# One core: a six-layer local-attention network on an in-order TensorE, its half-products joined and its orders rewritten

## The chip, the cores and the metric

The kernel runs on one NeuronCore of a Trainium2 chip. Its engines are TensorE (PE, with its weight loads shown as PEld), VectorE (DVE), ScalarE (ACT), GpSimd (POOL) and SyncE (SP), which issues the transfers. Each engine takes its instructions in the order in which the program lists them, and waits on semaphores. The metric is the device time of one execution in microseconds (us), lower is better. The kernel before was timed three times: 1816.58, 1816.97 and 1825.89 us, median 1816.97 us.

## The reference

All arithmetic is float32. An input of 4 batches x 512 positions x 128 channels is normalised and goes through two blocks; each is `x + s * silu(ffn(xn))`. The first block holds a retention layer (4 heads, head width 32, chunks of 64) and beside it a six-layer network, which takes nearly all the time:

```python
for i in range(DEPTH):                                   # DEPTH = 6
    x = attn_layer(shift_tokens(x), Wqkv[i], ...) + x    # 16 heads of 64, windows of 32
    x = ffn_layer(shift_tokens(x), ...) + x              # gated GELU, inner width 341

def attn_layer(x, Wqkv, qs, ksc, Wo):
    q, k, v = jnp.split(x @ Wqkv, 3, -1)                 # 128 -> 3 x 1024
    q, k = l2norm(q) * qs, l2norm(k) * ksc               # per head, then the rotary turn
    q = q * cos * scale + rotate_half(q) * sin * scale
    k = k * cos / scale + rotate_half(k) * sin / scale
    sim = bq @ bk2.T * 8                                 # 32 queries x (32 before + 32 own) keys
    attn = softmax(where(mask, -max, sim))
    return (attn @ bv2).reshape(b, n, 1024) @ Wo         # 1024 -> 128

def ffn_layer(x, ...):
    xn = layernorm(x) * g + bln
    a, gate = jnp.split(xn @ W1 + b1, 2, -1)             # 341 each
    return a * gelu(gate) @ W2 + b2
```

The second block (a causal attention and a mixture of experts) follows at the end of the program and is not touched.

## The kernel before

`build_network` works in tiles of 128 positions. A round is one batch in one layer (24 rounds), with 4 tiles, so there are 96 tiles. The program is a software pipeline written out by hand: stage g issues on each engine the parts of several tiles at once. On TensorE, stage g holds

- for tile g: `project_k`, `project_q`, `project_v` (each two products of 512 columns),
- for tile g-1: `transpose_qk` in four quarters (3 and 2 are k, 1 and 0 are q; four transposes each), and `scores` in two halves,
- for tile g-2: `transpose_p` in two halves,
- for tile g-3: `attend` in two halves.

Scores and attend are made of small products on parts of the array (64 rows by 32 or 64 columns); everything else uses all 128 rows and columns. One product in float32 appears in the trace as two records, one transpose as one.

Beside these, the stage's place in its round decides what else it holds, and it is named by that here. The **up stage** (g % 4 = 0) has the three steps of `ffn_up`, each a gate and a linear product (L668, L670). The **down stage** (1) has `ffn_down` (L677). The **out stage** (2) has the output projection in two halves of 256 columns (L650). The **centre stage** (3) has the layer norm's two products, xc (L655) and var (L659).

PSUM has eight banks: `qk_ps` (q in banks 0 and 1, k in 2 and 3), `sc_ps` (scores, then attend's output) and `ring`, two banks that all other products fill in turn. `bank_free` gives the semaphore that says that the ring's fill before last has been read; TensorE waits for it before it fills the bank again. Of readers, ScalarE copies v (L800), the transposes of q and k (`copy_qkT`, L793), those of p (`copy_pT`, L804) and attend's output (`copy_o`, L774); it also squares q and k (L811), takes exponentials (L784), GELU (L846, with a table load ahead and one behind) and the logarithm and root of the norms (`inverse_norms`, L819 to L825). VectorE does `row_max` (L942, L944, L953), `rotate` (L977, L981), `sum_squares` (L991), `row_sum` (L960, L965), `ffn_norm` (L1004, L1009), `ffn_gated` (L1015), `add_ffn` (L1022) and `add_attention` (L999). GpSimd does `add_terms` (L501), the Newton step of the norms, `scale_qk` (L492) and `scale_p` (L509). So a tile's chain is: project, square and rotate, norms, scale, transpose, copy, scores, row maximum, exponential, row sum, scale, transpose, copy, attend, copy, output projection.

The retention layer runs ahead of the network, 4 tiles long. Its `scores(t, k)` (L1262) multiply 32-row slices, one head per slice of rows; k = 0 is "low" (heads 0 and 1), k = 1 is "high" (heads 2 and 3), and the two heads of a call write to different banks.

## Time and profile before

| | us |
|---|---|
| median of three runs | 1816.97 |
| the profiled execution, whole | 1819.96 |
| its span in the profile | 1818.0 |
| TensorE busy | 1751.7 (96% of the span) |
| VectorE busy | 1452.8 (80%) |
| GpSimd busy | 1188.7 (65%) |
| ScalarE busy | 1161.2 (64%) |

The retention layer takes the first 99 us or so, the network's stages run from there to about 1718 us, and the second block ends the program. Of the 40 slices of the page, TensorE shows nine tenths busy in all but the first and a few at both ends. The granted clock is full from 81 us on, apart from a few short stretches; over the whole program its mean is 0.989. A row of the timeline is: start us, length us, engine, line, operation, tiles, shapes, how many records are merged in it, and in brackets the idle time before it and what ended that. The length of a matrix product includes the time in which its end still drains, so the distance between the starts of two rows is what the first one costs the engine.

### The profile page before, as it was taken

The numbers are of one execution on the slowest core, as the hardware profiler recorded it, in microseconds if no ns is written. First come the engines' busy times: TensorE is split into PE (matmuls) and PEld (weight loads), VectorE is DVE, ScalarE is ACT, GpSimd is POOL, SyncE is SP. The second block draws the span as 40 slices with busy tenths as digits, with TensorE's granted clock in tenths as the row PEclk, the third lists the DMA queues.
The fourth block names the chain that finished last, engine by engine and source line by source line (L and its number), as shares of the span: only waits on it lengthen the run. The fifth ranks groups of instructions, "written<-read, shape, count | busy, mean of one in ns | idle before, by whom it ended". The sixth has DMA issues, their size and how long they took to land. (4 is left out here: it accounts for less than half of the span.)

```text
span 1818.0 us, 70685 instructions
## 1 busy us (share of the span) xinstructions
PE 1751.7 (96%) x30348; PEld 1135.8 (62%) x30348; DVE 1452.8 (80%) x1677; ACT 1161.2 (64%) x2031; POOL 1188.7 (65%) x1285
## 2 busy tenths in 40 slices
PE   7988999999999999999999999999999999998888
PEld 6855665665666666566566566656666656655566
DVE  6588788888788878987778978878887788786585
ACT  4356667657666765765666766766776676575644
POOL 1059678787677777767767877777876777785000
PEclk8999999999999999999999999999999999999999
DMA  4023222323222332223323223223223222222031
GB/s 151 1 50 77 59 72 66 93 66 80 74 67 68 95 78 71 72 57 84 81 67 84 68 57 99 69 71 80 69 59 103 68 70 73 72 64 55 29 71 47
DMA packets 87669, 128.94 MB, mean 71 GB/s; under 512 B 26776, under 2 KB 32800, under 8 KB 87360
## 3 DMA queue, kind: packets, MB, share of 16 engines
q1 hardware_dynamic: 87360, 124.43, 26.6%
q8 instruction: 242, 3.96, 1.0%
q14 instruction: 67, 0.55, 0.1%
HBM read 25.70 MB, written 1.11 MB: 15 GB/s over the span
## 5 line engine op out<-in xcount | busy, mean ns | idle before, releaser
L501 POOL TENSOR_TENSOR lent<-t,lent 128x1024 f32<-128x1024 f32 x192 | 455.2, 2371 | 362.0 <-DVE lent L981 362.0
L492 POOL TENSOR_TENSOR lent<-lent,rn 128x512 f32<-128x512 f32 x384 | 398.9, 1071 | 13.8
L635 PEld LDWEIGHTS sc_ps<-shared,v_win 64*64 64x64 f32 x12288 | 196.6, 134 | 145.0 <-issue 143.6
L811 ACT ACTIVATE sq<-qk_ps 128x1024 f32<-128x1024 f32 x192 | 196.2, 1022 | 93.2 <-PE qk_ps L569 93.1
L584 PEld LDWEIGHTS ring<-ident,lent 128*128 128x128 f32 x1536 | 175.9, 140 | 117.7 <-issue 75.9
L584 PE MATMUL ring<-ident,lent 128*128 128x128 f32 x1536 | 241.3, 280 | 5.6 <-POOL lent L492 4.1
L509 POOL TENSOR_TENSOR shared<-shared,rden 128x512 f32<-128x512 f32 x192 | 196.4, 1044 | 72.2 <-DVE rden L965 72.2
L804 ACT COPY shared<-ring 128x512 f32<-128x512 f32 x190 | 110.0, 579 | 192.4 <-PE ring L619 191.5
L981 DVE TENSOR_TENSOR lent<-qk_ps,rot 128x1024 f32<-128x1024 f32 x192 | 232.6, 1211 | 0.0
L991 DVE TENSOR_REDUCE sums<-sq 128x16 f32<-128x1024 f32 x192 | 231.8, 1208 | 0.0
L977 DVE TENSOR_TENSOR t<-qk_ps,rot 128x1024 f32<-128x1024 f32 x192 | 229.2, 1194 | 1.3 <-ACT sq L811 1.2
L635 PE MATMUL sc_ps<-shared,v_win 64*64 64x32 f32 x12288 | 217.8, 220 | 1.2 <-ACT shared L804 1.1
L576 PE MATMUL ring<-wqkv,state 128*128 128x512 f32 x384 | 196.9, 594 | 0.0
L559 PE MATMUL qk_ps<-wqkv,state 128*128 128x512 f32 x384 | 196.5, 594 | 0.2 <-DVE shared L1565 0.2
L602 PEld LDWEIGHTS sc_ps<-kT,qT 64*32 64x32 f32 x12288 | 137.0, 105 | 88.9 <-issue 83.3
L602 PE MATMUL sc_ps<-kT,qT 64*32 64x64 f32 x12288 | 166.7, 224 | 22.8 <-issue 17.6
L942 DVE TENSOR_TENSOR sc_ps<-sc_ps,mask_f 128x1024 f32<-128x1024 f32 x96 | 118.3, 1232 | 85.0 <-PE sc_ps L602 84.2
L569 PE MATMUL qk_ps<-wqkv,state 128*128 128x512 f32 x384 | 181.5, 595 | 0.5 <-issue 0.5
L650 PE MATMUL ring<-shared,wo 128*128 128x256 f32 x768 | 173.8, 379 | 1.2 <-ACT shared L774 1.2
L774 ACT COPY shared<-sc_ps 128x512 f32<-128x512 f32 x192 | 113.0, 589 | 68.8 <-PE sc_ps L635 68.8
L650 PEld LDWEIGHTS ring<-shared,wo 128*128 128x128 f32 x768 | 142.2, 190 | 19.1 <-ACT shared L774 1.3
L999 DVE TENSOR_TENSOR xa<-ring,state 64x256 f32<-64x256 f32 x96 | 40.6, 423 | 128.7 <-PE ring L650 127.0
(222 smaller groups left out, 2736.4 us busy)
## 6 DMA issues: line engine op xcount, KB each, us to landing
v_win<-v_tok SPq DMA_DIRECT2D x1488, 64.0 KB, 2.0
wqkv<-in_w_qkv SPq DMA_DIRECT2D x18, 512.0 KB, 3.7
spread<-gate_rows SPq DMA_DIRECT2D x32, 128.0 KB, 3.6
wo<-in_w_o SPq DMA_DIRECT2D x6, 512.0 KB, 3.9
w<-in_w SPq DMA_DIRECT2D x6, 341.0 KB, 3.3
w<-in_w SPq DMA_DIRECT2D x6, 192.0 KB, 3.0
r_xtok<-in_x SPq DMA_DIRECT2D x4, 256.0 KB, 3.7
out_x<-xo SPq DMA_DIRECT2D x4, 256.0 KB, 2.3
```

Source lines behind the costliest of these rows:

```text
L492: nc.gpsimd.tensor_tensor(by_head(quarter(qkn, f)), by_head(quarter(qkn, f)), rn[:, 8 * f:8 * (f + 1)].unsqueeze(2).to_broadcast([P, 8, DH ...
L501: nc.gpsimd.tensor_tensor(half(qkn, k), half(t1, k), half(t2, k), ALU.add).then_inc((q_added, k_added)[k], 1)
L509: nc.gpsimd.tensor_tensor(by_head(quarter(pn, f)), by_head(quarter(pe_, f)), rden[:, 8 * f:8 * (f + 1)].unsqueeze(2).to_broadcast([P, 8, D ...
L559: nc.tensor.matmul(qk_ps[:, f, :], tile_of(g), quarter(wqkv, f), start=True, stop=True).then_inc(q_full, 1)
L576: nc.tensor.matmul(ring_bank("v", g, f), tile_of(g), quarter(wqkv, 4 + f), start=True, stop=True).then_inc(v_full, 1)
L584: ins = nc.tensor.transpose(to[:, n * P:(n + 1) * P], qkn[:, c * P:(c + 1) * P], ident[:, :])
L602: ins = nc.tensor.matmul(sc_ps[WIN * q:WIN * (q + 1), par, 64 * pair:64 * (pair + 1)], qT[64 * par:64 * (par + 1), pair, WIN * q:WIN * (q ...
L635: ins = nc.tensor.matmul(sc_ps[64 * par:64 * (par + 1), part, P * pair + WIN * q:P * pair + WIN * (q + 1)], v_win[64 * part:64 * (part + 1 ...
L650: ins = nc.tensor.matmul(to[:, 0:2 * P], wo[:, c, :], oT[:, c, 2 * P * f:2 * P * (f + 1)], start=(c == 0), stop=(c == PAIRS - 1))
L977: nc.vector.tensor_tensor(by_head(half(t1, k)), by_head(of), rot[:, l % 2, 2 * k, s:s + 1, :].to_broadcast([P, HEADS, DH]), ALU.mult).then ...
L981: nc.vector.tensor_tensor(half(t2, k).rearrange("p (h s d) -> p h s d", s=2, d=DH // 2), swapped, rot[:, l % 2, 2 * k + 1, s:s + 1, :].to_ ...
L991: nc.vector.tensor_reduce(sums[:, HEADS * k:HEADS * (k + 1)], by_head(half(sq, k)), AX.X, ALU.add).then_inc(sums_ready, 1)
```

## The change

All of it is in `build_network`, except the last item.

- Attend's two halves stand next to each other, and so do the scores' two halves; before, other work stood between them.
- The output projection of a round is one product of 512 columns per pair of heads, but for the last round, where it stays in two parts. `add_attention` becomes one pair of additions of 512 columns.
- The fills var, w2, wo (output projection), xc and the second and third steps of `ffn_up` leave the ring while 0 < g < 96. They go to k's two PSUM banks, once k of tile g has been squared and rotated (`k_sq`, `k_rot`); the next `project_k` waits until the lent bank has been read.
- The order of TensorE, ScalarE and VectorE within a stage is rewritten; the rows below show it. On GpSimd, only the last stage differs.
- Retention's scores take the two heads of a call in turn (batch outside, head inside).

TensorE, the down stage of a round before. In it, `qk_ps` with L569 is k, with L559 q; `ring` with L576 is v, with L584 a transpose of q or k, with L619 one of p; L635 is attend, L602 the scores:

```order
L569 MATMUL qk_ps<-wqkv,state 128x512 x2
L576 MATMUL ring<-wqkv,state 128x512
L584 MATMUL ring<-ident,lent 128x128 x4
L559 MATMUL qk_ps<-wqkv,state 128x512
L584 MATMUL ring<-ident,lent 128x128 x4
L559 MATMUL qk_ps<-wqkv,state 128x512
L635 MATMUL sc_ps<-shared,v_win 64x32 x32
L584 MATMUL ring<-ident,lent 128x128 x4
L576 MATMUL ring<-wqkv,state 128x512
L635 MATMUL sc_ps<-shared,v_win 64x32 x32
L584 MATMUL ring<-ident,lent 128x128 x4
L677 MATMUL ring<-gel,w 128x512 x3
```

The same stage now (L584 is k, L591 v, L572 q, L599 a transpose of q or k, L647 attend, L688 `ffn_down`):

```order
L584 MATMUL qk_ps<-wqkv,state 128x512 x2
L591 MATMUL ring<-wqkv,state 128x512
L572 MATMUL qk_ps<-wqkv,state 128x512
L599 MATMUL ring<-ident,lent 128x128 x4
L572 MATMUL qk_ps<-wqkv,state 128x512
L599 MATMUL ring<-ident,lent 128x128 x4
L591 MATMUL ring<-wqkv,state 128x512
L599 MATMUL ring<-ident,lent 128x128 x4
L647 MATMUL sc_ps<-shared,v_win 64x32 x64
L599 MATMUL ring<-ident,lent 128x128 x4
L688 MATMUL qk_ps<-gel,w 128x512 x3
```

Attend is one block, each projection moved ahead by one place, v's second half directly before transpose 1, and `ffn_down` writes to k's bank.

TensorE, the second part of the out stage before, from the last transpose of q on (L650 is the output projection):

```order
L584 MATMUL ring<-ident,lent 128x128 x4
L650 MATMUL ring<-shared,wo 128x256 x8
L602 MATMUL sc_ps<-kT,qT 32x64 x32
L619 MATMUL ring<-ident,shared 128x128 x4
L650 MATMUL ring<-shared,wo 128x256 x8
L602 MATMUL sc_ps<-kT,qT 32x64 x32
L619 MATMUL ring<-ident,shared 128x128 x4
```

The same now (L631 is a transpose of p, L663 the output projection, L617 the scores):

```order
L599 MATMUL ring<-ident,lent 128x128 x4
L631 MATMUL ring<-ident,shared 128x128 x4
L663 MATMUL qk_ps<-shared,wo 128x512 x8
L617 MATMUL sc_ps<-kT,qT 32x64 x64
L631 MATMUL ring<-ident,shared 128x128 x4
```

The first transpose of p has moved from behind half of the output projection and half of the scores to directly behind the last transpose of q.

ScalarE, the end of the up stage before (L846 GELU, L804 `copy_pT`, L819 to L825 the norms):

```order
L846 ACTIVATE gel<-ring,col 85x512
L899 ACT_TABLE_LOAD
L819 ACTIVATE raised<-sums,low_col 128x32
L821 ACTIVATE lnss<-raised,low_col 128x32
L825 ACTIVATE rs<-lnss 128x32
L804 COPY shared<-ring 128x512 x2
```

The same now:

```order
L847 ACTIVATE gel<-qk_ps,col 85x512
L897 ACT_TABLE_LOAD
L805 COPY shared<-ring 128x512
L820 ACTIVATE raised<-sums,low_col 128x32
L822 ACTIVATE lnss<-raised,low_col 128x32
L826 ACTIVATE rs<-lnss 128x32
L805 COPY shared<-ring 128x512
```

One copy of p's transposes now stands ahead of the norms. On VectorE, `ffn_gated(up, 2)` stands ahead of `sum_squares(g, 0)` now, and `sum_squares(g, 1)` ahead of `ffn_gated(up, 0)`; `add_attention` stands once, at the head of the centre stage.

The diff, cut to its core:

```diff
-        def first_half_of(g):
-            r = round_at(g, 2, 1)
-            return LAST if g == TILE_COUNT + 1 else r if r != LAST else None
+        def out_parts(r):
+            return 2 if r == LAST else 1
...
+        def lends(g):
+            return 0 < g < TILE_COUNT
...
+        in_k = {f: g for f, g in all_fills if lends(g) and (f[0] in ("var", "w2", "wo", "xc") or f[0] in ("gate", "lin") and f[2] in (1, 2,))}
+        of_ring = [f for f, g in all_fills if f not in in_k]
+        of_k = [f for f, g in all_fills if f in in_k]
+        place = {f: n for fills in (of_ring, of_k) for n, f in enumerate(fills)}
+        lent = {(in_k[f], place[f] % 2): f for f in of_k}
...
+            return qk_ps[:, 2 + place[fill] % 2, :] if fill in in_k else ring[:, place[fill] % 2, :]
...
+            n = place[fill] - 2
+            if fill in in_k:
+                if n >= 0 and in_k[of_k[n]] == in_k[fill]:
+                    return [emptied(of_k[n])]
+                return [(k_sq, in_k[fill] + 1), (k_rot, 2 * (in_k[fill] + 1))]
+            return [emptied(of_ring[n])] if n >= 0 else []
...
+                if (g - 1, f) in lent:
+                    pe.wait_ge(*emptied(lent[g - 1, f]))
                 nc.tensor.matmul(qk_ps[:, 2 + f, :], tile_of(g), quarter(wqkv, 2 + f), start=True, stop=True).then_inc(k_full, 1)
...
-                pe.wait_ge(oT_copied, 2 * (TILES * r + 2 * (f + 1)))
+                pe.wait_ge(oT_copied, 2 * (TILES * r + n * (f + 1) // P))
                 to = ring_bank("wo", r, f)
                 for c in range(PAIRS):
-                    ins = nc.tensor.matmul(to[:, 0:2 * P], wo[:, c, :], oT[:, c, 2 * P * f:2 * P * (f + 1)], start=(c == 0), stop=(c == PAIRS - 1))
+                    ins = nc.tensor.matmul(to[:, 0:n], wo[:, c, :], oT[:, c, n * f:n * (f + 1)], start=(c == 0), stop=(c == PAIRS - 1))
...
+                    attend(g - 3, 0)
                     attend(g - 3, 1)
...
                     scores(g - 1, 0)
-                if tile_there(g - 2) and centre is None:
-                    transpose_p(g - 2, 0)
-                if out_1 is not None:
-                    output_projection(out_1, 1)
-                if tile_there(g - 1):
                     scores(g - 1, 1)
...
-                for h in (2 * k, 2 * k + 1):
-                    rows = slice(RK * h, RK * (h + 1))
-                    for b in range(B):
+                for b in range(B):
+                    for h in (2 * k, 2 * k + 1):
+                        rows = slice(RK * h, RK * (h + 1))
```

## Rows read from the trace of the kernel before

**Rows 1.** The page, part 1: each engine's busy time, share of the span and instructions.
```profile
PE 1751.7 (96%) x30348; PEld 1135.8 (62%) x30348; DVE 1452.8 (80%) x1677; ACT 1161.2 (64%) x2031; POOL 1188.7 (65%) x1285
```

**Rows 2.** Timeline of PE, one down stage: start, length, line, tiles, records.
```profile
756.35 1.88 PE L569 MATMUL qk_ps<-wqkv,state 128*128 128x512 f32 x4
758.07 1.02 PE L576 MATMUL ring<-wqkv,state 128*128 128x512 f32 x2
758.93 0.60 PE L584 MATMUL ring<-ident,lent 128*128 128x128 f32 x4
759.37 1.02 PE L559 MATMUL qk_ps<-wqkv,state 128*128 128x512 f32 x2
...
760.66 1.02 PE L559 MATMUL qk_ps<-wqkv,state 128*128 128x512 f32 x2
761.62 1.13 PE L635 MATMUL sc_ps<-shared,v_win 64*64 64x32 f32 x64
762.68 0.66 PE L584 MATMUL ring<-ident,lent 128*128 128x128 f32 x4
763.18 1.02 PE L576 MATMUL ring<-wqkv,state 128*128 128x512 f32 x2
...
768.36 0.86 PE L602 MATMUL sc_ps<-kT,qT 64*32 64x64 f32 x64
769.15 0.66 PE L619 MATMUL ring<-ident,shared 128*128 128x128 f32 x4
769.74 0.90 PE L602 MATMUL sc_ps<-kT,qT 64*32 64x64 f32 x64
...
771.06 1.88 PE L569 MATMUL qk_ps<-wqkv,state 128*128 128x512 f32 x4
```

**Rows 3.** Timeline of PE, a centre stage's joined scores, and the up stage's start.
```profile
736.03 1.56 PE L602 MATMUL sc_ps<-kT,qT 64*32 64x64 f32 x128
737.52 1.13 PE L659 MATMUL ring<-xsq,mean_w 128*128 128x512 f32 x2
...
738.96 1.88 PE L569 MATMUL qk_ps<-wqkv,state 128*128 128x512 f32 x4
```

**Rows 4.** Timeline of PE near the end: both halves of attend back to back.
```profile
1690.16 2.07 PE L635 MATMUL sc_ps<-shared,v_win 64*64 64x32 f32 x128
1692.16 1.09 PE L619 MATMUL qk_ps<-ident,shared 128*128 128x128 f32 x8
```

**Rows 5.** Timeline of PE, an out stage: half of the output projection.
```profile
715.55 3.62 PE L650 MATMUL ring<-shared,wo 128*128 128x256 f32 x16
719.10 0.86 PE L602 MATMUL sc_ps<-kT,qT 64*32 64x64 f32 x64
```

**Rows 6.** Timeline of DVE, an up stage: k's second rotation.
```profile
744.75 1.21 DVE L981 TENSOR_TENSOR lent<-qk_ps,rot 128x1024 f32<-128x1024 f32 x1
```

**Rows 7.** Timeline of ACT: a transpose's copy, and var's logarithm near the end.
```profile
763.38 0.59 ACT L793 COPY qT<-ring 128x512 f32<-128x512 f32 x1 [0.48 <-PE ring L584]
...
1666.15 0.69 ACT L837 ACTIVATE xsq<-ring,eps_col 128x512 f32<-128x512 f32 x1 [1.95 <-PE ring L659]
```

**Rows 8.** Timeline of PE: the transpose that waited for that logarithm.
```profile
1666.98 0.63 PE L584 MATMUL ring<-ident,lent 128*128 128x128 f32 x4 [0.43 <-ACT xsq L837]
```

**Rows 9.** Timeline of POOL, a down stage: scaling of q, k and p.
```profile
757.61 4.05 POOL L492 TENSOR_TENSOR lent<-lent,rn 128x512 f32<-128x512 f32 x4
...
764.79 2.04 POOL L509 TENSOR_TENSOR shared<-shared,rden 128x512 f32<-128x512 f32 x2 [0.17 <-DVE rden L965]
```

**Rows 10.** Timeline of ACT: start of the norms in the up stage.
```profile
755.01 0.32 ACT L819 ACTIVATE raised<-sums,low_col 128x32 f32<-128x32 f32 x1
```

**Rows 11.** Timeline of PE, retention: one call of scores, and two in a row.
```profile
60.03 1.68 PE L1262 MATMUL r_ring<-rT 32*128 32x128 f32 x16 [0.24 <-DVE at L1540]
...
83.12 2.79 PE L1262 MATMUL r_ring<-rT 32*128 32x128 f32 x32 [0.32 <-ACT rT L1416]
```

**Rows 12.** Line L1262: who waited for it (us, times).
```profile
  DVE at L1540: 10.6, 4
```

More of the change, by code:

```diff
@@ L381, in stage_fills @@
             fills += [(k, up, 0) for k in ("gate", "lin")] * (up is not None)
+            fills += [(k, up, 1) for k in ("gate", "lin")] * (up is not None)
+            fills += [("v", g, 1)] * tile_there(g)
             fills += [("t", g - 1, 1)] * tile_there(g - 1)
-            fills += [("v", g, 1)] * tile_there(g)
-            fills += [(k, up, 1) for k in ("gate", "lin")] * (up is not None)
+            if g == TILE_COUNT + 1:
+                fills += [("w2", down, 0), ("wo", LAST, 0)]
             fills += [("t", g - 1, 0)] * tile_there(g - 1)
-            fills += [("w2", down, 0)] * (down is not None)
@@ L387, in stage_fills @@
             fills += [("xc", centre, 0)] * (centre is not None)
             fills += [(k, up, 2) for k in ("gate", "lin")] * (up is not None)
-            fills += [("wo", out_0, 0)] * (out_0 is not None)
+            fills += [("w2", down, 0)] * (down is not None and g != TILE_COUNT + 1)
             fills += [("p", g - 2, 0)] * tile_there(g - 2)
-            fills += [("wo", out_1, 1)] * (out_1 is not None)
-            fills += [("var", spread, 0)] * (spread is not None)
+            if out is not None:
+                fills += [("wo", out, out_parts(out) - 1)]
@@ L393, in stage_fills @@
+            fills += [("var", centre, 0)] * (centre is not None)
             fills += [("p", g - 2, 1)] * tile_there(g - 2)
             return fills
-        all_fills = [f for g in range(STAGES) for f in stage_fills(g)]
-        p_home = [("p", TILE_COUNT - 1, f) for f in range(2)]
-        third_home = [("gate", LAST, 1), ("lin", LAST, 2)]
-        in_ring = [f for f in all_fills if f not in p_home and f not in third_home]
-        homes = {f: (ring[:, n % 2, :], in_ring[n - 2] if n >= 2 else None) for n, f in enumerate(in_ring)}
@@ L538, in ring_bank @@
             def ring_bank(*fill):
-                before = bank_free(*fill)
-                if before:
-                    pe.wait_ge(before[0], before[1])
+                for signal, n in bank_free(*fill):
+                    pe.wait_ge(signal, n)
                 return bank_of(*fill)
@@ L701, in _ @@
                 if tile_there(g):
-                    project_q(g, 1)
+                    project_q(g, 0)
                 if tile_there(g - 1):
                     transpose_qk(g - 1, 2)
+                if up is not None:
+                    ffn_up(up, 0)
+                    ffn_up(up, 1)
                 if g == 1:
@@ L707, in _ @@
                 if tile_there(g):
-                    project_q(g, 0)
+                    project_v(g, 1)
                 if g == 1:
                     tail.out_product(pe, 3)
-                if up is not None:
-                    ffn_up(up, 0)
-                if g == TILE_COUNT + 1:
-                    ffn_down(down)
-                    output_projection(out_0, 0)
-                if tile_there(g - 3):
-                    attend(g - 3, 0)
                 if tile_there(g - 1):
@@ L721, in _ @@
                     tail.out_product(pe, 1)
-                if tile_there(g):
-                    project_v(g, 1)
-                if up is not None:
-                    ffn_up(up, 1)
+                if g == TILE_COUNT + 1:
+                    ffn_down(down)
+                    output_projection(LAST, 0)
                 if tile_there(g - 3):
+                    attend(g - 3, 0)
                     attend(g - 3, 1)
@@ L729, in _ @@
                     transpose_qk(g - 1, 0)
-                if down is not None and g != TILE_COUNT + 1:
-                    ffn_down(down)
                 if centre is not None:
@@ L874, in _ @@
                     norm.silu(act, 0)
+                if g == 1:
+                    tail.copy_out(act, 3)
+                if tile_there(g - 1):
+                    copy_qkT(g - 1, 2)
                 if up is not None:
@@ L1033, in _ @@
                     norm.gated_x1(dve, 1)
-                if out_1 is not None:
-                    add_attention(out_1, 1)
+                if out is not None:
+                    add_attention(out, out_parts(out) - 1)
                 if g == TILE_COUNT + 3:
@@ L1057, in _ @@
                     ffn_gated(up, 1)
+                if g == 1:
+                    tail.add_out(dve, 3)
                 if tile_there(g):
```

144 lines of the change are left out of this document (66 added, 78 removed).

## The prediction

> **What bounds the kernel now.** I read the page first, then the timeline of TensorE through one whole round, then those of the three other engines beside it. The page shows TensorE busy for 96% of the span and VectorE, the next, for 80% [rows 1]. The timeline says more: within a round TensorE's rows follow each other with no idle time in brackets, in all four kinds of stage [rows 2, 3, 5]. So the network's 96 stages are set by what TensorE's queue costs, row start to row start. The other engines matter only where one of them would deliver later than TensorE asks. The change shall therefore be costed twice: what it takes from TensorE's queue, and which deliveries its new order asks for earlier than they come.
>
> **What the joins take away.** Distances between starts, all in the down stage [rows 2]. A projection of two products costs 1.72 us, a single one 0.86, a group of four transposes 0.44 (758.93 to 759.37). But q's second product ahead of attend costs 0.96 (760.66 to 761.62), and the transposes behind attend 0.50 (762.68 to 763.18). So entering the small products costs 0.10 and leaving them 0.06. A half of attend costs 1.06, two are 2.12; where both halves stand together they cost 2.00 [rows 4]. One block instead of two saves 0.12 + 0.10 + 0.06 = 0.28 us, in every stage.
>
> A half of the scores costs 0.79 (768.36 to 769.15), and the transposes of p between the halves 0.59, which is 0.15 above 0.44 [rows 2]. Joined scores cost 1.49 [rows 3]. So the join saves 2 x 0.79 - 1.49 + 0.15 = 0.24. The centre stage has this already, so it counts in three stages of four.
>
> By the Trainium skill (TensorEngine Tiling (Array Packing), "Key Properties") a change of tiling mode drains TensorE. The trace agrees that each switch costs something, 0.10 in and 0.06 out; the sum uses those rows.
>
> The output projection: half of it, 16 records of 256 columns, costs 3.55 us [rows 5], 0.22 a record. A record of 512 columns costs 0.43 (1.72 / 4, [rows 2]), so 16 of them cost 6.88, and 0.09 for going on to small products, 6.97. Fewer, longer products thus save 7.10 - 6.97 = 0.13 and no more: the engine pays by columns, not by instructions. With the transposes of p ahead of it, the out stage's second part goes from 3.55 + 0.79 + 0.49 + 3.55 + 0.79 = 9.17 to 0.44 + 6.97 + 1.49 = 8.90, a saving of 0.27 that includes the scores' join.
>
> Gross, a round saves 0.52 (up) + 0.52 (down) + 0.55 (out) + 0.28 (centre) = 1.87 us.
>
> **What the new order asks too early.** I lay the new stage out with the same distances. From the stage's start: k 0 to 1.72, v's first half to 2.58, q to 3.44, transpose 3 to 3.88, q to 4.74, transpose 2 to 5.18. In the down, out and centre stages v's second half follows to 6.04, transpose 1 to 6.58, attend to 8.58, transpose 0 to 9.07.
>
> (a) Transpose 1 fills the ring bank that transpose 2 filled, with just one product between them. ScalarE starts a copy 0.70 us after the transposes start (762.68 in [rows 2], 763.38 in [rows 7]) and takes 0.59, so it is done at 4.74 + 1.29 = 6.03. TensorE goes on 0.14 after the end of such a reading (1666.84 in [rows 7], 1666.98 in [rows 8]): 6.17 instead of 6.04. Loss 0.13. Bounds: 0 if the copy comes a little sooner, 0.5 if ScalarE is still at an exponential.
>
> (b) In the up stage the first step of the FFN stays in the ring, to 6.90. The second step needs k's bank, and VectorE ends k's rotation at 745.96 [rows 6], 7.00 after that stage's start (738.96, [rows 3]). With 0.10 for the signal that is a loss of 0.20. VectorE gets no instruction more ahead of it than before. Bounds 0 and 0.6.
>
> (c) In the out stage the first transpose of p now stands right behind transpose 0, at 9.07, while before half a projection and half the scores stood ahead of it. Its data come from GpSimd, which starts `scale_p` 8.44 after the stage's start (764.79 - 756.35, [rows 2, 9]), and half of the 2.04 us later has the first half: 9.46, with the signal 9.56. Loss 0.49, which includes (a). Then the output projection waits for both copies of attend's output, now of the joined block: attend ends at 8.71, the copies run 0.13 to 1.3 after it, TensorE sees them at 10.1, and the transposes end at 10.0. Loss 0.1. Together 0.6, bounds 0.2 and 1.2. In the down and centre stages `ffn_down` or xc stands between and covers this.
>
> (d) The lent banks' readers: `add_ffn` reads w2 for 1.5 us and is done about half a microsecond ahead of the next `project_k`; `add_attention` runs beside the scores and the second transposes of p; var's logarithm is in the bank that `project_k` takes second. Cost 0; if the cover goes, up to 0.5 a round for the first of them.
>
> (e) In the up stage ScalarE now copies a bank of p ahead of the norms. Those started 16.05 into the stage ([rows 10] less 738.96), now up to 0.59 later [rows 7], 16.6. From there GpSimd took 2.60 us to start scaling and a quarter of 4.05 for the first piece [rows 9]: with the signal 20.3. The up stage lasted 17.39 (738.96 to 756.35) and now 17.39 - 0.52 + 0.20 = 17.1, so this is 3.2 into the next one, where it is wanted at 3.44, since transpose 3 stands behind one projection more. Cost 0, with 0.2 us of slack.
>
> Losses: 0.20 + 0.13 + 0.6 + 0.13 = 1.06. Net, a round saves about 0.8 us, and 22 rounds at full overlap 17.5 us.
>
> **Outside.** The first stages of the network, where other engines are late, carry the same joins: 2 us, bounds 0 and 4. At the end, the steps of the last `ffn_up` of a full stage stand in the ring one right behind the other and wait for GELU and gate, but so they did for attend: 0, bounds -3 and +3. In retention, one call of scores costs 1.61 us for 16 records, two calls 2.79 or less [rows 11]; with the heads in turn two slices of rows can work at once, and a call could fall to half. Eight calls at 0.8 are 6.4. But VectorE's masking (L1540) stands behind four of them [rows 12] and takes its own time, so I take 3, bounds 0 and 6.5. The Trainium skill (TensorE: Matmul & The Clock Gate, Part 3) has it that products in distinct row groups run concurrently. By that rule it would be the whole 6.4; no row here shows two heads in turn.
>
> **Sum.** 17.5 + 2 + 3 = 22.5 us. The profiled execution took 1820.0 us, so it becomes 1797.5; the median of the runs lies 3 us under it, at 1817.0, which gives 1794.
>
> **Rivals.**
>
> R1, the cover holds: none of the waits (a) to (c) shows, since signals come a little sooner than I count. Then a round saves 1.87, 22 rounds 41, with 2 and 3 outside 46: 1771. For it: (a) is only 0.13 and (b) only 0.20. Against it: (c) rests on GpSimd's chain, which nothing in the change speeds up.
>
> R2, the gaps are no cost. If 0.10 and 0.06 belong to the small products themselves, the joins give back only the 0.12 and 0.09, about 0.75 a round gross, and the waits eat it: 0 in the body, 3 to 5 outside, 1813. Against it: the scores joined and apart are both measured, 1.49 and 2 x 0.79.
>
> R3, slower, by (e). The loop from scores through VectorE's row maximum, ScalarE's norms and GpSimd's scaling to transpose 3 has 0.2 us of slack in the up stage. VectorE waits there for the third linear product before it may sum q's squares, GELU's table load and a copy stand ahead of the norms. Each microsecond beyond the slack is one for each of 22 rounds. The kernel gets slower if this chain comes more than 22.5 / 22 = 1.0 us later than I have it; at 1.6 us, say, it takes 35 and the time is 1830. For it: ScalarE's order is strict, and three things moved ahead of the norms. Against it: transpose 3 itself moved back by 0.86.
>
> R4, of the same sign as mine but less: (a) and (c) at their upper bounds, 0.9 a round more, so the body gives nothing and what is outside stays: 1812.
>
> A page of the skill speaks against such joins too: TensorEngine Tiling (Array Packing), "PSUM Bottleneck", says that a faster TensorE can leave the emptying of PSUM as the bound. Here that is (a), (c) and R4.
>
> **Chances.** Mine 0.55, R1 0.18, R2 and R4 together 0.17, R3 0.10. Within 0.5% (9 us, about what a measurement can tell from no change) is 1808 to 1826. R2 and R4 fall in it, and R3 partly; a tail of mine falls in it too. Faster 0.78, same 0.14, slower 0.08. The range goes from near R1 to near R2 and R4: 1773 to 1810.
>
> **What would show it.** In the profile after: joined attend at 2.00 us and joined scores at 1.49; the output projection at about 6.97; transpose 1 waiting some 0.13 for ScalarE; the up stage's second gate product waiting 0.2 for VectorE's rotation; the out stage's first transpose of p waiting 0.4 to 0.5 for GpSimd; calls of retention's scores near 0.8. The up stage should last 17.1 us, the down stage 14.3 instead of 14.7, the out stage as before, the centre stage 0.15 less. The prediction is wrong if the out stage is clearly shorter than before, if transpose 3 of the down stage waits, or if a joined block costs as much as two halves.

## The result and the profile after

The changed kernel takes 1858.53 us (median of 6 runs, 1856.40 to 1862.62), the kernel before 1823.35 us on the same chip (6 runs, 1816.58 to 1829.72). The ratio on record is 1.0201, with a 95% interval of 1.0177 to 1.0224 (the two medians alone give 1.0193): some 2% slower. I had said 1794 us, and faster; even the range, 1773 to 1810, lies below.

The page of the changed kernel, parts 1 and 3, against [rows 1]:

```profile
span 1856.3 us, 69925 instructions
PE 1743.4 (94%) x29980; PEld 1091.1 (59%) x29980; DVE 1448.5 (78%) x1631; ACT 1143.3 (62%) x2031; POOL 1190.1 (64%) x1285
...
q8 instruction: 239, 3.92, 0.9%
```

TensorE is busy for 8 us less and the span is 38 us longer. So the engine sits idle for longer, and the question is where. The view of TensorE's waits (us in all, times, longest us), first of before:

```profile
PE sc_ps L602 <- issue: 17.6, 14, 2.4
```

and of after, largest first:

```profile
PE sc_ps L647 <- issue: 27.9, 23, 2.1
PE sc_ps L617 <- issue: 22.2, 20, 2.0
PE ring L599 <- issue: 6.4, 4, 2.3
```

L647 is attend and L617 the scores. "issue" means that the profile shows nothing that TensorE waited for, neither a semaphore nor another engine. The growth is in the two joined blocks. Before, the scores (L602) had the same entry, and 7 of its 14 waits, 12.8 of the 17.6 us, lie in the centre stage, whose scores were joined already.

The timeline of TensorE, an out stage of after without such a wait (it answers to [rows 3] to [rows 5]):

```profile
656.69 1.02 PE L591 MATMUL ring<-wqkv,state 128*128 128x512 f32 x2
657.62 0.63 PE L599 MATMUL ring<-ident,lent 128*128 128x128 f32 x4
658.17 2.07 PE L647 MATMUL sc_ps<-shared,v_win 64*64 64x32 f32 x128
660.17 0.65 PE L599 MATMUL ring<-ident,lent 128*128 128x128 f32 x4
661.13 0.66 PE L631 MATMUL ring<-ident,shared 128*128 128x128 f32 x4 [0.30 <-POOL shared L523]
661.62 7.03 PE L663 MATMUL qk_ps<-shared,wo 128*128 128x512 f32 x16
668.59 1.74 PE L617 MATMUL sc_ps<-kT,qT 64*32 64x64 f32 x128
670.25 0.66 PE L631 MATMUL ring<-ident,shared 128*128 128x128 f32 x4
```

Here the block of attend costs 2.00 us and the output projection 6.97, as predicted. And two blocks with the wait, attend in a later out stage, and the scores in the up stage two stages on:

```profile
725.97 1.58 PE L647 MATMUL sc_ps<-shared,v_win 64*64 64x32 f32 x90
728.80 0.78 PE L647 MATMUL sc_ps<-shared,v_win 64*64 64x32 f32 x38 [1.26 <-issue]
...
769.24 1.12 PE L617 MATMUL sc_ps<-kT,qT 64*32 64x64 f32 x90
771.41 0.63 PE L617 MATMUL sc_ps<-kT,qT 64*32 64x64 f32 x38 [1.05 <-issue]
```

The block stops in the midst of its 128 records, with nothing to wait for between one record and the next.

Length of a stage, from one tile's first `project_k` to the next's, for tiles 8 to 95 (22 stages of each kind, 21 of the centre; us):

| stage | before: shortest, mean | after: shortest, mean |
|---|---|---|
| up | 17.39, 17.70 | 16.84, 17.85 |
| down | 14.66, 14.78 | 14.21, 15.31 |
| out | 19.00, 19.02 | 18.95, 19.93 |
| centre | 13.71, 14.40 | 13.45, 14.71 |
| a round | 64.76, 65.90 | 63.45, 67.80 |

The shortest stages gained 1.31 us a round, the means lost 1.90. What lies between shortest and mean grew from 1.14 to 4.35 us, times some 22 rounds 70 us. Outside the network's body, the first `project_k` starts at 94.41 instead of 99.30.

**Where the gaps lie.** I numbered all instructions of TensorE in the trace from the first one on: weight loads and products (a small product of this kernel is two of each), and the semaphore instructions between them, without which the count does not come out. In both kernels the gaps of over 0.7 us fall on every 256th: number 193 or 194 of 256. The instruction queue, q8, moves 3.92 MB in 239 packets, 16 KB each, which is 256 instructions of 64 bytes. Between 180 and 1640 us there are 207 such boundaries in after, and at 41 of them TensorE stalls for over 0.7 us beyond the usual distance of its records, 63.5 us in all; before, 12 of 215, 19.9 us. A stall is always tied to a packet. For the 41: the packet's transfer took 0.9 to 1.7 us (median 1.2), TensorE went on 1.2 to 1.6 us after the end of it, and when it started a median of 128 instructions were left before the boundary. From the start of the transfer to going on it is 2.2 to 3.0 us, median 2.5. Single ones: transfer 726.45 to 727.41, TensorE empty from 727.3, on at 728.80; transfer 768.87 to 770.14, empty from 770.1, on at 771.41.

So the theory after the result is this. TensorE's instructions come in pieces of 256, and the next piece is usable some 2.5 us after its transfer starts, which is often no earlier than halfway through the present one. Projections, at 0.43 us per load and product ([rows 2]: 1.72 for four), use up 128 instructions in some 27 us. A joined attend block uses 256 in 2.00 us and joined scores 256 in 1.49. A boundary that falls late in such a block finds its piece not there. Half a block has 128 instructions and slower work ahead of it, so that the 128 instructions before a boundary nearly always reach back into that.

The Trainium skill (Runtime: NRT & Kernel Launch, "Instruction fetch mechanics") says that an engine's instructions are refilled in blocks of 16 KiB, 256 instructions, and that crossing a boundary is "mostly hidden", since engines issue more slowly than the blocks come. The size agrees with 16 KB a packet here. That it is hidden holds at 203 of 215 boundaries before and fails at 41 of 207 after (stalls of over 0.7 us).

**What a stall can cost beyond itself.** The granted clock of TensorE fell from its full level (2.4 GHz) to half (1.2 GHz) for 3.4 us in nine places of after between 180 and 1640 us, and in one of before. Each of these ten stretches begins beside a stall: from 0.1 us before TensorE goes on to 1.8 us after it. The profile of experiment 1, where the stalls are few, has none there. One of them, from 549.1 to 552.5 us, in a centre stage:

```profile
548.17 1.02 PE L672 MATMUL qk_ps<-xsq,mean_w 128*128 128x512 f32 x2 [1.98 <-issue]
...
549.80 3.23 PE L584 MATMUL qk_ps<-wqkv,state 128*128 128x512 f32 x4
552.87 1.02 PE L591 MATMUL ring<-wqkv,state 128*128 128x512 f32 x2
```

The four records of `project_k` cost 3.07 us here, and 1.72 at the full clock. Over the nine stretches TensorE's records take 12.6 us more than their like elsewhere, over the one before 1.3. The mean clock of the program, 0.979 after and 0.989 before, agrees.

### The profile page after: what moved, and what is told of

The parts are those of the page before. It is cut to its first block and busy times, and to the rows that moved or that the text cites. A ratio compares the mean times of both kernels' runs of the same rounds, so it can differ in the third digit from the quotient of the medians.

```text
span 1856.3 us, 69925 instructions
## 1 busy us (share of the span) xinstructions
PE 1743.4 (94%) x29980; PEld 1091.1 (59%) x29980; DVE 1448.5 (78%) x1631; ACT 1143.3 (62%) x2031; POOL 1190.1 (64%) x1285
## 3 DMA queue, kind: packets, MB, share of 16 engines
q8 instruction: 239, 3.92, 0.9%
## 5 line engine op out<-in xcount | busy, mean ns | idle before, releaser
L599 PEld LDWEIGHTS ring<-ident,lent 128*128 128x128 f32 x1536 | 179.7, 142 | 181.8 <-issue 144.3
L599 PE MATMUL ring<-ident,lent 128*128 128x128 f32 x1536 | 241.0, 280 | 11.9 <-issue 6.4
L647 PE MATMUL sc_ps<-shared,v_win 64*64 64x32 f32 x12288 | 205.1, 220 | 29.2 <-issue 27.9
L647 PEld LDWEIGHTS sc_ps<-shared,v_win 64*64 64x64 f32 x12288 | 191.8, 135 | 48.1 <-issue 46.6
L572 PE MATMUL qk_ps<-wqkv,state 128*128 128x512 f32 x384 | 197.2, 596 | 0.6 <-DVE shared L1560 0.6
L591 PE MATMUL ring<-wqkv,state 128*128 128x512 f32 x384 | 196.3, 593 | 0.0
L775 ACT COPY shared<-sc_ps 128x512 f32<-128x512 f32 x192 | 103.1, 589 | 135.6 <-PE sc_ps L647 135.6
L584 PE MATMUL qk_ps<-wqkv,state 128*128 128x512 f32 x384 | 182.5, 597 | 0.7 <-issue 0.7
L617 PE MATMUL sc_ps<-kT,qT 64*32 64x64 f32 x12288 | 160.5, 226 | 23.1 <-issue 22.2
L617 PEld LDWEIGHTS sc_ps<-kT,qT 64*32 64x32 f32 x12288 | 138.9, 105 | 59.4 <-issue 52.4
L663 PE MATMUL qk_ps<-shared,wo 128*128 128x512 f32 x368 | 166.8, 607 | 0.7 <-ACT shared L775 0.3
L998 DVE TENSOR_TENSOR xa<-qk_ps,state 64x512 f32<-64x512 f32 x46 | 31.7, 690 | 144.4 <-PE qk_ps L663 143.6
L794 ACT COPY kT<-ring 128x512 f32<-128x512 f32 x192 | 112.4, 585 | 33.7 <-PE ring L599 22.2
```

The source lines that it names most:

```text
L572: nc.tensor.matmul(qk_ps[:, f, :], tile_of(g), quarter(wqkv, f), start=True, stop=True).then_inc(q_full, 1)
L591: nc.tensor.matmul(ring_bank("v", g, f), tile_of(g), quarter(wqkv, 4 + f), start=True, stop=True).then_inc(v_full, 1)
L599: ins = nc.tensor.transpose(to[:, n * P:(n + 1) * P], qkn[:, c * P:(c + 1) * P], ident[:, :])
L617: ins = nc.tensor.matmul(sc_ps[WIN * q:WIN * (q + 1), par, 64 * pair:64 * (pair + 1)], qT[64 * par:64 * (par + 1), pair, WIN * q:WIN * (q ...
L647: ins = nc.tensor.matmul(sc_ps[64 * par:64 * (par + 1), part, P * pair + WIN * q:P * pair + WIN * (q + 1)], v_win[64 * part:64 * (part + 1 ...
```

## The experiments

All were made from one of the two kernels, and were timed beside the kernel before (1818.6 to 1819.1 us on those chips).

### 1. The halves of attend apart again

```diff
+                if tile_there(g - 3) and tile_there(g):
+                    attend(g - 3, 0)
                 if tile_there(g):
                     project_v(g, 1)
...
                 if tile_there(g - 3):
-                    attend(g - 3, 0)
+                    if not tile_there(g):
+                        attend(g - 3, 0)
                     attend(g - 3, 1)
```

> Against the kernel after, only attend is split again: its first half stands ahead of v's second half and transpose 1, its second half behind them. Fetch theory: TensorE's instructions come in pieces of 16 KB (256 instructions), a piece needs some 3.4 us from the last boundary, and a joined block of 256 small instructions in 2.0 us outruns it. Splitting takes away most of the 34 us that attend's blocks lose in the kernel after, and gives back the join's 0.28 us x 88 stages = 25 us: about 1848 us, with no attend block idle inside for over 0.3 us more than a few times. Rival, the new waits on semaphores (lent banks, order of the copies) are the cause: attend's stalls stay and the join's saving is lost, 1880 us.

Measured 1804.92 us, ratio 0.9925 (0.9908 to 0.9942): 54 us less than the changed kernel, and faster than before. That is far more than I expected, and the number of stalls is the main reason: 9 instead of 41, 11.0 us instead of 63.5. The larger waits of its TensorE between 180 and 1640 us:

```profile
PE sc_ps L617 <- issue: 5.5, 6, 1.9
PE qk_ps L672 <- issue: 1.9, 2, 1.4
PE ring L631 <- issue: 1.6, 2, 0.9
```

Attend is gone from the list, and even the scores, still joined, stall in 6 places instead of 17. The body (tiles 8 to 95) is 49.5 us shorter, and the stalls are 52.4 us less. That these two are so near is partly chance: a round's shortest stages grew from 63.45 to 64.47 us, 22 us in 22 rounds, as the join's saving went, and 12.6 us of halved clock went with the stalls.

### 2 and 3. The halves of the scores apart, alone and with attend's

In the three stages other than the centre one:

```diff
+                early = tile_there(g - 1) and centre is None
+                if early and out is None:
+                    scores(g - 1, 0)
                 if tile_there(g - 2):
                     transpose_p(g - 2, 0)
+                if early and out is not None:
+                    scores(g - 1, 0)
...
                 if tile_there(g - 1):
-                    scores(g - 1, 0)
+                    if not early:
+                        scores(g - 1, 0)
                     scores(g - 1, 1)
```

> Against the kernel after, only the scores are split again in the up, down and out stages (around the first transposes of p, or around the output projection). Fetch theory: the scores' blocks lost 38 us, of which those of the three kinds of stage are some 28; the join's 0.24 us x 66 = 16 us come back, and attend's blocks stall less too, since half a block follows them more slowly: 1840 us, bounds 1830 and 1850. Rival, waits on semaphores: 1858 + 16 = 1874 us.

> Both splits at once; the lent banks, the joined output projection, the order of the other engines and retention's heads in turn stay as in the kernel after. Fetch theory: the body goes back to within about 1 us a round of the kernel before, whose rounds it had stalled little, plus the waits on ScalarE and VectorE of the new order (0.5 to 1 us a round); the head is 4 to 5 us shorter. About 1830 us, bounds 1815 and 1845. Rival, semaphores and lending cause the loss: 1858 + 25 + 16 = 1899 us.

Measured: the scores alone 1864.3 us (ratio 1.0249, 1.0228 to 1.0269), outside the bounds of 1830 to 1850 and nearer the rival's forecast; both 1830.7 (1.0061, 1.0040 to 1.0081), as expected. With attend joined, parting the scores takes little away: 37 stalls, 54.5 us. With both apart 4 are left, 7.1 us, and yet this is 26 us slower than experiment 1. Two ordinary waits came with it (180 to 1640 us):

```profile
PE sc_ps L617 <- ACT qT L803: 11.1, 22, 0.6
PE qk_ps L679 <- DVE lent L988: 6.0, 17, 0.4
```

The time as expected thus had another make-up than I thought. In the new order the first half of the scores asks for the last copy of q and k before ScalarE has made it; with the scores alone apart, the same wait comes to 8.0 us in 21 places, which is a part of that miss. So in this order joined scores are the better choice, and joined attend is not.

### 4. The same kernel with its boundaries moved

32 tiny products, 128 instructions, ahead of the network:

```diff
+            for _ in range(32):
+                nc.tensor.matmul(ring[:, 0, 0:8], ident[:, :], ident[:, 0:8], start=True, stop=True)
```

> The kernel after with 32 tiny products of 8 columns (128 instructions: each is two weight loads and two products) ahead of the network on TensorE, into a ring bank that nobody has filled yet; nothing else changes. Fetch theory: the stalls stay at the same place when TensorE's instructions are counted (every 256th, 193 modulo 256 from the first product), and so fall into other blocks of the network, half a block further; the sum of them stays within 15 us, so 1845 to 1875 us. Rival, semaphores: the long gaps stay in the same stages and blocks as in the kernel after, and the time is 1858 + 2 us.

Measured 1868.77 us (ratio 1.0279, 1.0241 to 1.0316). The stalls are again at number 193 or 194 of 256, now in other blocks: 33 of them, 48.5 us. They go with the count of instructions, not with a place in the program. The time did not fall with them, since the network started 12.8 us later (107.2 us) and its first eight stages took 8 us more, while its body was 16 us shorter. A shift by half a piece doesn't cure it.

### 5 to 7. One part of the change alone, on the kernel before

Retention's heads in turn; attend joined; scores joined:

```diff
-                for h in (2 * k, 2 * k + 1):
-                    rows = slice(RK * h, RK * (h + 1))
-                    for b in range(B):
+                for b in range(B):
+                    for h in (2 * k, 2 * k + 1):
+                        rows = slice(RK * h, RK * (h + 1))
```

```diff
-                if tile_there(g - 3):
-                    attend(g - 3, 0)
                 if tile_there(g - 1):
                     transpose_qk(g - 1, 1)
...
                 if tile_there(g - 3):
+                    attend(g - 3, 0)
                     attend(g - 3, 1)
```

```diff
-                if tile_there(g - 2) and centre is not None:
+                if tile_there(g - 2):
                     transpose_p(g - 2, 0)
-                if tile_there(g - 1):
-                    scores(g - 1, 0)
-                if tile_there(g - 2) and centre is None:
-                    transpose_p(g - 2, 0)
                 if out_1 is not None:
                     output_projection(out_1, 1)
                 if tile_there(g - 1):
+                    scores(g - 1, 0)
                     scores(g - 1, 1)
```

> The kernel before, with nothing changed but retention's scores, whose two heads now take turns. If the 5 us that the network starts earlier in the kernel after come from there: ratio 0.9975, 4 to 5 us less. Rival, they come from the order of the first stage (project_k ahead of the tail's transposes): less than 2 us.

> The kernel before, with nothing changed but attend's first half moved down to its second. Fetch theory: the join saves 0.28 us in 93 stages, 26 us, but the joined block of 256 instructions lies close to the scores' halves, and TensorE runs dry at every 256th instruction as in the kernel after: 20 to 45 us of stalls more than before, so 1815 to 1840 us, and not faster than before by more than 4 us. Rival, the lent banks or the other engines' order are what cost: 1818 - 26 = 1792 us.

> The kernel before, with nothing changed but the scores' halves joined in all stages (the first transposes of p ahead of them). Attend stays split, as in e1. Fetch theory: the piece around the scores is reached with time in hand because the stretch ahead of it is slow, so few stalls come: 16 us saved less some 5, 1807 us (bounds 1800 and 1818). Rival, any joined block costs as much: 1835 us or more.

Heads alone: 1813.43 us, ratio 0.9972 (0.9954 to 0.9989), the network's first product at 94.83 instead of 99.30. A gain, as expected.

Attend alone: 1869.12 us, ratio 1.0274 (1.0250 to 1.0298), slower than either forecast and even than the whole change. 37 stalls, 47.5 us, instead of 12 and 19.9. A block of it:

```profile
653.03 1.83 PE L635 MATMUL sc_ps<-shared,v_win 64*64 64x32 f32 x111
655.63 0.47 PE L635 MATMUL sc_ps<-shared,v_win 64*64 64x32 f32 x17 [0.77 <-issue]
```

The waits of its TensorE between 180 and 1640 us, largest first:

```profile
PE sc_ps L602 <- issue: 27.8, 24, 2.5
PE ring L584 <- ACT gel L845: 15.0, 21, 0.7
PE sc_ps L635 <- issue: 12.5, 21, 0.9
```

About 28 of its 50 us are stalls. Only a part of them lies inside attend (L635); the scores (L602), of which just the centre stage's are joined, went from 16.0 to 27.8 us by the same view. So a half block stalls too, and it does so more often behind a joined one. The second line is an ordinary wait that this edit alone brings into the up stage, whose shortest went from 17.39 to 18.38. The shortest of the three other kinds together fell by 0.63, so a shortest round is longer by 0.37 us, 8 us in all. The other 14 us or so lie ahead of tile 8 (8 us, 3 of them before the network starts), in the clock and in smaller waits, and I didn't split them further.

Scores alone: 1834.96 us, ratio 1.0089 (1.0057 to 1.0120), where I had expected 1807. The stalls stayed as they were, 13 and 19.3 us. The rise is in the out stage, shortest 19.54 instead of 19.00, and it is again a wait on a bank of the ring:

```profile
660.96 3.69 PE L650 MATMUL ring<-shared,wo 128*128 128x256 f32 x16 [0.62 <-DVE xa L996]
```

With the transposes of p ahead of it, the projection's second half comes to its bank while VectorE still adds from it. The lent banks and the projection in one product take this wait away in the full change. So the time is at the rival's 1835 us, but what makes it up is this wait (13.7 us in 22 places) and not stalls: joined scores alone, without joined attend ahead of them, hardly raised their number (13, and 12 before).

### 8. Fewer instructions in the joined block

Attend leaves out one of its two parts (so its sums are incomplete), and four products over all rows stand in its place: some 144 instructions a block instead of 256.

```diff
-                            for part in range(2):
+                            for part in range(1):
...
                 if f == 1:
+                    for n in range(4):
+                        ins = nc.tensor.matmul(sc_ps[:, 1, P * n:P * (n + 1)], ident[:, :], ident[:, :], start=True, stop=True)
                     ins.then_inc(av_full, 1)
```

> The kernel after, with attend joined as there, but it leaves out the products of one of its two parts (the output is not the reference's), and has four products of 128 columns on full rows in their place, which take 0.86 us in 16 instructions. So the block lasts about 1.9 us as before, with some 140 instructions instead of 256; all waits, banks and orders are those of the kernel after. Fetch theory: the stalls of attend and most of those of the scores go, 1795 to 1810 us. Rival (lending, the other engines' order, or the join as such): no change beyond the block's own 0.1 us a stage, 1848 to 1858 us.

Measured 1872.8 us, ratio 1.0308 (1.0282 to 1.0335). Both forecasts rested on a block as long as before, and it isn't:

```profile
731.18 2.06 PE L647 MATMUL sc_ps<-shared,v_win 64*64 64x32 f32 x64
733.17 1.16 PE L654 MATMUL sc_ps<-ident 128*128 128x128 f32 x8
734.16 0.60 PE L599 MATMUL ring<-ident,lent 128*128 128x128 f32 x4
```

Half the products still take 1.99 us: 31 ns a record instead of 16. With both parts, neighbours alternate between the two halves of the rows and between two PSUM banks; with one part they do neither. With 0.99 for the four others the block costs 2.98 us, 0.98 more than 2.00, and over 93 stages that is 91 us. On top of 1858.5 it would make 1950; the time is 77 us lower. The stalls are nearly gone, 4 and 5.2 us, while the blocks are still joined, and no stretch of halved clock is left in the body: 58 and 13 us less, 71 of the 77. So it is not the joining as such (a bank, a switch of tiling) that stalls, but the instructions per time. Its time alone would have said nothing, since the block's length changed as well; the trace bears the theory out.

### 9. The version that the experiments point to

Experiment 1, and the output projection in two halves again in every round, the first half right behind transpose 0:

```diff
-            return 2 if r == LAST else 1
+            return 2
...
+                if out is not None and out != LAST:
+                    output_projection(out, 0)
                 if tile_there(g - 2):
                     transpose_p(g - 2, 0)
```

The rest of the edit follows from this: the counts that the engines wait for, and `add_attention`, which adds each half by itself again.

> The kernel with attend's halves split again (1804.9 us, ratio 0.9925), and the output projection in two halves again in every round: the first half right behind transpose 0, then the first transposes of p, then the second half. If the out stage's remaining excess (median 19.31 us there, where 18.9 is what the queue alone would cost) is the wait of p's transposes for GpSimd, the first half covers it: out stage 18.9 to 19.0, no waits for scale_p, 0.4 a round less, some 9 us: 1796, ratio 0.988. The rival: the halves cost 0.13 more and the wait was covered or is late elsewhere: out stage unchanged at 19.3, ratio 0.992 to 0.995. The instruction theory expects no more than the joined scores' 7 us of issue gaps in either case.

Measured 1796.97 us (6 runs), ratio 0.9874 (0.9850 to 0.9897), the fastest of all, 22 us below the kernel before. Its out stage:

```profile
710.46 0.65 PE L600 MATMUL ring<-ident,lent 128*128 128x128 f32 x4
710.95 3.62 PE L664 MATMUL qk_ps<-shared,wo 128*128 128x256 f32 x16
714.40 0.60 PE L632 MATMUL ring<-ident,shared 128*128 128x128 f32 x4
714.84 3.62 PE L664 MATMUL qk_ps<-shared,wo 128*128 128x256 f32 x16
718.39 1.77 PE L618 MATMUL sc_ps<-kT,qT 64*32 64x64 f32 x128
```

In experiment 1 the transposes of p (L631) stood directly behind transpose 0 (L599), and began 0.73 us after it instead of 0.49:

```profile
710.33 0.66 PE L599 MATMUL ring<-ident,lent 128*128 128x128 f32 x4
711.06 0.66 PE L631 MATMUL ring<-ident,shared 128*128 128x128 f32 x4
```

The median out stage fell from 19.31 to 18.86 us, as forecast. Half a projection that covers GpSimd is worth more than the 0.13 us saved by one product. A whole mean round is shorter by 0.26 us only, since the centre stage gave some of it back (mean 13.99 to 14.25).

### 10. A run of small products by itself

The changed kernel with 512 small products in a row ahead of the network, 1024 records, 2048 instructions:

```diff
+            for _ in range(16):
+                for q in range(4):
+                    for pair in range(4):
+                        for par in range(2):
+                            nc.tensor.matmul(ring[WIN * q:WIN * (q + 1), par, 64 * pair:64 * (pair + 1)],
+                                             ident[64 * par:64 * (par + 1), WIN * q:WIN * (q + 1)],
+                                             ident[64 * par:64 * (par + 1), 0:64], start=True, stop=True)
```

> The changed kernel with one unbroken run of 512 small products of the scores' shape (1024 records, 2048 instructions, eight pieces of 256) ahead of the network. If TensorE were fed without limit, the run would cost 1.49 us per 128 records, 12 us. The instruction theory: each piece of 256 takes as long as its transfer and what lies around it, at least 2.5 and up to 3.4 us, so the run takes 20 to 27 us, with gaps of 1 to 2 us only where the count of instructions passes a multiple of 256 plus 193, each ended by nothing but the queue's own issue, and within the pieces the pace stays at 5.8 ns an instruction. The rival (another cause of the gaps in the network, such as reading busy PSUM banks or a semaphore): 12 to 14 us, and no gaps.

One run, 1872.73 us. What counts is its timeline of TensorE:

```profile
94.25 4.02 PE L695 MATMUL ring<-ident 64*32 64x64 f32 x224
98.83 2.46 PE L695 MATMUL ring<-ident 64*32 64x64 f32 x128 [0.56 <-issue]
102.83 2.46 PE L695 MATMUL ring<-ident 64*32 64x64 f32 x128 [1.54 <-issue]
106.29 2.46 PE L695 MATMUL ring<-ident 64*32 64x64 f32 x128 [1.00 <-issue]
109.74 2.46 PE L695 MATMUL ring<-ident 64*32 64x64 f32 x128 [1.00 <-issue]
113.47 2.46 PE L695 MATMUL ring<-ident 64*32 64x64 f32 x128 [1.27 <-issue]
117.20 2.46 PE L695 MATMUL ring<-ident 64*32 64x64 f32 x128 [1.27 <-issue]
120.65 0.90 PE L695 MATMUL ring<-ident 64*32 64x64 f32 x32 [1.00 <-issue]
121.48 1.98 PE L584 MATMUL qk_ps<-wqkv,state 128*128 128x512 f32 x4
```

and the queues between 98 and 121 us:

```profile
DMA packets 6, 0.10 MB, mean 4 GB/s; under 512 B 0, under 2 KB 0, under 8 KB 0
...
q8 instruction: 6, 0.10, 1.6%
```

The run takes 27.2 us. From the first stop on it stops after every 128 records, that is 256 instructions, and a piece comes every 3.45 to 4.00 us. (The boundary within the first row, 96 records in, had its packet before, at 88.10.) Each of the six full pieces has one packet in it, which brings the next piece, and no other transfer runs. The packet begins 1.0 to 1.6 us after the last boundary and takes 0.9 to 1.2 us, and TensorE goes on 1.2 to 1.5 us after its end. There is no semaphore in this run and no reader of its bank: the rivals' 12 to 14 us without gaps are out. One thing was off: within a piece the pace is 2.46 us for 128 records, not 1.49, so the products overlap less than the scores do; they are listed in another order, and no run tried which part of the order does it.

## Why the prediction was wrong

**The step that failed** is the first: "So the network's 96 stages are set by what TensorE's queue costs, row start to row start." With it went the sum's use of 2.00 and 1.49 as the price of a joined block in every stage. They are what the block costs when its instructions are there. The missing term is the supply of instructions: 43.6 us more of stalls over 0.7 us, which experiments 1, 6, 8 and 10 tie to the joined attend and to instructions per time, and 11 us more from the halved clock beside them. The prediction put this term at nothing without naming it. The trace of before had it already: 14 issue waits in L602, 17.6 us in all. They looked to me like missing records, since no semaphore was named; this one is the plainest:

```profile
210.23 1.47 PE L602 MATMUL sc_ps<-kT,qT 64*32 64x64 f32 x121
214.00 0.31 PE L602 MATMUL sc_ps<-kT,qT 64*32 64x64 f32 x7 [2.30 <-issue]
```

A missing record leaves the next block where it was; here the whole block is 2.3 us longer. Nor is a record missing: each of the 24 joined blocks of scores in the trace of before has its 128.

In the body, 22 rounds, the account is: 29 us gained by the shortest stages (1.31 a round), 43.6 lost to more stalls, 11 to the clock, and some 15 to what is left, which makes a loss of about 41 (1.90 a round is 42).

**The joins' prices** (0.28 and 0.24 a stage, 0.13 for the projection) were nearly right. Attend and the projection cost 2.00 and 6.97 us in the rows above, and 2.00 is also the median distance of the 96 joined attend blocks in the trace of after. The scores cost more than I took from one row [rows 3]: median 1.60, and 1.51 is undercut by a tenth of the blocks only, where I had 1.49. The shortest stages of the four kinds are 16.84, 14.21, 18.95 and 13.45 us; I had 17.1, 14.3, "as before" (19.00) and 0.15 less (13.56). A round's shortest stages gained 1.31, and I had said 0.8 net, 1.87 gross.

**Loss (a)**, transpose 1 waiting for ScalarE: 656.69 to 657.62 is 0.93 instead of 0.86, so 0.07, where I had 0.13.

**Loss (b)**, the second gate in the up stage: the wait is there, 0.16 us in this row where I had 0.20, but in 12 stages only.

```profile
760.79 1.10 PE L679 MATMUL qk_ps<-xn,w 128*128 128x512 f32 x2 [0.16 <-DVE lent L979]
```

**Loss (c)**, the transposes of p behind transpose 0: 660.17 to 661.13 is 0.96 instead of 0.49, a loss of 0.47 where I had 0.49, with GpSimd named. It varies from stage to stage (0.49 to 0.96 in all but one of 22, median 0.86) and vanishes where a stall came just before. Experiment 9 puts its worth at 0.45 us in the median out stage; its time is 8 us below that of experiment 1.

**(d)** and **(e)**, at nothing, hold: between 180 and 1640 us neither the readers of the lent banks nor transpose 3 of the down stage appears among TensorE's larger waits. So rival R3, the one on the slower side, had the sign and not the mechanism; its price was for the norms' chain, which never came late there. The other rivals all lay on the faster side.

**Retention's heads**: a call went from 1.61 to 1.09 us and two from 2.79 to 1.98, not to half, yet the network starts 4.5 us sooner (experiment 5) where I took 3.

```profile
70.96 1.16 PE L1257 MATMUL r_ring<-rT 32*128 32x128 f32 x16
...
79.63 1.98 PE L1257 MATMUL r_ring<-rT 32*128 32x128 f32 x32 [0.32 <-ACT rT L1411]
```

**What is open.** The excess of the mean stages over the shortest grew by 70 us in all. Stalls over 0.7 us are 43.6 of it and the halved clock 11. The other 15 or so are waits (b) and (c) where they come, shorter stalls, and what these delay; I didn't split them. Nor did any run show what sets the moment at which a transfer starts: among the stalls of after, 0 to 261 instructions were left then, and it came a median of 2.7 us after the last boundary, while at the 166 boundaries without a stall it came after 1.1 us, with 162 left. So the stalls need both, a fast stretch ahead of the boundary and a transfer that starts late, and only the first was changed here. Why a stall is followed by the half clock in some places and not in others is open too. A way to make it start earlier was not tried.

## What to carry to other kernels

Count the instructions of a stretch beside its time. Here attend as one run of 256 instructions at 8 ns each, weight loads included, went with a stall of over 0.7 us at 41 of 207 boundaries, and attend as two runs of 128 with large products between them at 9 of 214 (the scores joined in both); that outweighs the 0.28 us that one run saves over two. No length between the two was tried. An idle time whose releaser is "issue" in the midst of an unbroken block was no gap of the record here: compare the block's length with its fellows', and count instructions from one such gap to the next. Ahead of a product that asks another engine for its data early, put work that needs no one, even where it costs a little more itself.

## What the runs showed of the hardware

- TensorE's instructions come in packets of 16 KB, 256 of them. In the stalls of after the transfer takes 0.9 to 1.7 us and TensorE goes on 1.2 to 1.6 us after its end; in an unbroken run of small products 256 instructions take 3.45 us or more, 13.5 ns each, where the scores' own pace is 5.8 ns.
- Beside a stall TensorE's granted clock can fall to half for 3.4 us: nine times at 41 stalls in after, once at 12 before, never at the 9 of experiment 1.
- Small products that take turns with their neighbour in rows and in PSUM bank overlap with it: attend's records cost 16 ns each in turn and 31 ns with one part alone (experiment 8), and in retention, with 32 rows a head, two heads in turn took 1.98 us instead of 2.79 for 32 records. Rows and banks changed together in both, so no run tells which of the two it is.
